# A decoder block's expert stage: blocks of 64 rows instead of 128, two tiles at a time

## The chip, the cores and the metric

The kernel runs on one core of one Trainium2 chip. The metric is device time in microseconds from start to end of one execution, as the median of several runs. The profile is one further execution, with a span from its first to its last instruction and a time of its own.

## The reference

All in float32; x is 2 x 1024 x 256. Three steps, each on the layer norm of what stands before it and added to it:

```python
x = x + attn(layernorm(x))          # causal, 16 heads of 64, rotary; relu(out @ W_o1) @ W_o2, normalised
x = x + xattn(layernorm(x), ctx)    # 16 heads of 16 over 77 context rows, masked
xf = layernorm(x).reshape(-1, 256)  # 2048 rows
val, idx = top_k(sigmoid(xf @ expert_sel.T), 4)      # 4 of 64 experts per row
gates[row, idx] = val
h = einsum('nd,kde->nke', xf, keys)                  # keys: 64 experts, 256 x 128
out = einsum('nke,kev->nv', relu(h) * gates[:, :, None], values)   # values: 64 experts, 128 x 256
x = x + out
```

The kernel computes the last step only for the four chosen experts of each row: 8192 pairs of a row and an expert.

## The kernel before

Attention and cross-attention come first and are not touched. While cross-attention ends, every row's four experts are chosen, and for each pair a place in the buffer `xs` in the chip's memory is worked out. An expert's pairs lie together, filled up to whole tiles of P = 128 rows; so `MOE_TILES` = 8192 / 128 + 64 = 128 tiles are enough whatever is chosen, and a tile belongs to one expert. `tiles_used` rounds up the counts, `owners` works out each tile's expert in eight steps (`owner`, `iota_t`, lines 1701 and 1702), and a product on TensorE lays it on all partitions as `etile` (integers) and `etile_f` (floats). POOL scatters the normalised rows to `xs` with 64 indirect DMAs; unused places keep the blank rows that 16 DMAs of SP wrote earlier.

Then comes the expert loop, 128 tiles, each engine with its own order of work written out by hand:

- SP (`load_tile`) loads a tile of `xs` into a ring of 8 (`RING`).
- TensorE (`tile_T`, line 1007) turns it with two transposes through the identity; ScalarE (`tile_in`, 1318) copies the result to `xgT`.
- ScalarE (`keys_of`, 1312 and 1313) reads the tile's expert number from `etile` into a register and copies this expert's keys, 128 x 256, from `keys`, which holds all of them, to `ksel`.
- TensorE (`tile_keys`, 1015) forms the 128 x 128 hidden values, already turned: the keys are the stationary operand, the rows move.
- VectorE (`hidden`, 1821) takes the relu into `hT`.
- TensorE (`tile_values`) reads the expert number into a register (1023) and multiplies `hT` by this expert's `vals` at a dynamic address (1025). A float32 product is two passes of weight load and matmul each.
- VectorE (`result`, 1843) copies 128 x 256 to a ring of 8 in `ysb`. Every fourth tile `destinations` (1829 to 1836) works out where each row goes.
- POOL (`scatter_rows`, 537) sends the tile's rows to `yg` with one indirect DMA; blank rows have a destination out of bounds and are dropped.

TensorE's order in turn n is transposes of tile n, keys of n-1, values of n-2:

```python
for n in range(MOE_TILES + 2):
    if n < MOE_TILES:
        tile_T(n, n, n // RING)
    if 1 <= n <= MOE_TILES:
        tile_keys(n - 1, n - 1)
    if n >= 2:
        tile_values(n - 2, n - 2)
```

After the loop SP loads `yg` back in 16 pieces, and VectorE adds each row's four results by their gates (1857).

Of the kernel before, what the change touches and what calls it, by code (L numbers as in the profile page):

```python
# [53 lines left out]
NOTES = TT * TOPK  # L54
HID = 128

MOE_TILES = BATCH * SEQ * TOPK // P + EXPERTS
RING = 8
GROUP = 4
XBUF = 3  # L60
# [48 lines left out]
def build_program(nc, t):  # L109
    ctx = ExitStack()  # L110
    with ctx:
        def sem(name):
            return ctx.enter_context(nc.semaphore(name))

        def sb_in(c, name, shape, dt=F32):
            return c.enter_context(nc.sbuf_tensor(name, shape, dt))
# [128 lines left out]
        iota_t = sb_in(m4, "iota_t", [EXPERTS, MOE_TILES])  # L245
        iota_ee = sb_in(m4, "iota_ee", [EXPERTS, P])
        iota_j = sb_in(m4, "iota_j", [P, GROUP, TOPK])
        owner = sb_in(m4, "owner", [EXPERTS, MOE_TILES])
# [7 lines left out]
        xgT = sb_in(m3, "xgT", [P, 2, KT * P])  # L256
        ksel = sb_in(m3, "ksel", [P, 4, KT * HID])
        hT = sb_in(m3, "hT", [P, 2, P])
        ysb = sb_in(m3, "ysb", [P, RING, DIM])
        etile = sb_in(m3, "etile", [P, MOE_TILES], I32)  # L260
# [35 lines left out]
        s_m = sem("s_m"); s_mv = sem("s_mv"); s_map = sem("s_map")  # L296
        s_ld = [sem(f"s_ld{i}") for i in range(RING)]
        s_t3 = sem("s_t3"); s_xg = sem("s_xg")
        s_dst = sem("s_dst"); s_dj = sem("s_dj")
        s_f1 = sem("s_f1"); s_h = sem("s_h"); s_f2 = sem("s_f2"); s_y = sem("s_y")  # L300
        s_ys = [sem(f"s_ys{i}") for i in range(RING)]
# [75 lines left out]
        def _(sp):  # L377
# [69 lines left out]

            for n in range(MOE_TILES):
                if n >= RING:
                    sp.wait_ge(s_t3, n - RING + 1)  # L450
                    sp.wait_ge(s_dst, (n - RING) // GROUP + 1)
                load_tile(n)

            sp.wait_ge(s_f2, MOE_TILES)
# [89 lines left out]
        def _(pe):  # L544
# [452 lines left out]
            counts_and_ranks(LAST)  # L997
            bases(LAST)
            pe.wait_ge(s_own, 1)
            pe.matmul(sc[:, 1, 0:MOE_TILES], iota_ee[:], owner[:], start=True, stop=True).then_inc(s_m, 1)  # L1000
            pe.wait_ge(s_map, 1)

            def tile_T(n, s, use):
                pe.wait_ge(s_ld[s % RING], use * 16 + 16)

                for k in range(KT):
                    last = pe.transpose(tb[s % 2][:, P * k:P * (k + 1)], xin[:, s % RING, P * k:P * (k + 1)], ident[:])  # L1007
                last.then_inc(s_t3, 1)

            def tile_keys(n, s):  # L1010


                pe.wait_ge(s_xg, n + 1)
                for k in range(KT):
                    last = pe.matmul(sc[:, s % 2, 0:P], ksel[:, s % 4, HID * k:HID * (k + 1)], xgT[:, s % 2, P * k:P * (k + 1)],  # L1015
                                     start=k == 0, stop=k == KT - 1)
                last.then_inc(s_f1, 1)

            def tile_values(n, s):

                if isinstance(n, int) and n == 0:
                    pe.wait_ge(s_vals, 16)
                e = pe.value_load(etile[0:1, bass.ds(n, 1)], min_val=0, max_val=EXPERTS - 1)
                pe.wait_ge(s_h, n + 1)
                pe.matmul(sc[:, 2 + s % 2, 0:DIM], hT[:, s % 2, :], vals[:, bass.ds(e, 1), :].rearrange("p o d -> p (o d)"),  # L1025
                          start=True, stop=True).then_inc(s_f2, 1)

            for n in range(MOE_TILES + 2):
                if n < MOE_TILES:
                    tile_T(n, n, n // RING)  # L1030
                if 1 <= n <= MOE_TILES:
                    tile_keys(n - 1, n - 1)
                if n >= 2:
                    tile_values(n - 2, n - 2)

        @block.scalar
        def _(act):
# [269 lines left out]

            act.wait_ge(s_map, 1)
            act.wait_ge(s_keys, 16)
            def keys_of(n, s):  # L1310

                e = act.value_load(etile[0:1, bass.ds(n, 1)], min_val=0, max_val=EXPERTS - 1)
                act.activation(ksel[:, s % 4, :], keys[:, bass.ds(e, 1), :].rearrange("p o d -> p (o d)"), ACT.Copy)  # L1313

            def tile_in(n, s):

                act.wait_ge(s_t3, n + 1)
                act.activation(xgT[:, s % 2, :], tb[s % 2][:, 0:KT * P], ACT.Copy).then_inc(s_xg, 1)  # L1318

            keys_of(0, 0)  # L1320
            with act.Fori(0, MOE_TILES // 8 - 1) as it:
                for i in range(8):
                    tile_in(it * 8 + i, i)
                    keys_of(it * 8 + (i + 1), i + 1)
            for n in range(MOE_TILES - 8, MOE_TILES):
                tile_in(n, n)
                if n + 1 < MOE_TILES:
                    keys_of(n + 1, n + 1)

            for i in range(TILES_IN):  # L1330
                act.wait_ge(s_comb, i + 1)
# [3 lines left out]
        def _(dve):  # L1335
# [320 lines left out]
            def tiles_used(k):  # L1656
                dve.wait_ge(s_cnt, k + 1)
                if rank_bank[k] is rb:
                    dve.wait_ge(s_rk, k + 1)
                then(dve.tensor_scalar(tiles_i[:, 0], counted, float(P - 1), None, ALU.add))  # L1660
                then(dve.tensor_scalar(tiles_i[:, 1], tiles_i[:, 0], P.bit_length() - 1, None, ALU.arith_shift_right))
# [148 lines left out]
                dve.wait_ge(s_md, made[0])  # L1810

            dve.wait_ge(s_m, 1)
            dve.tensor_copy(etile_f[:], sc[:, 1, 0:MOE_TILES])
            do(dve.tensor_copy(etile[:], sc[:, 1, 0:MOE_TILES]))
            dve.sem_inc(s_map, 1)
            gates()

            def hidden(n, s):

                dve.wait_ge(s_f1, n + 1)  # L1820
                dve.tensor_scalar(hT[:, s % 2, :], sc[:, s % 2, 0:P], 0.0, None, ALU.max).then_inc(s_h, 1)  # L1821

            def destinations(g):

# [14 lines left out]
            def result(n, s):  # L1839
                dve.wait_ge(s_f2, n + 1)  # L1840
                if n >= RING:
                    dve.wait_ge(s_ys[s % RING], 16 * (n // RING))
                dve.tensor_copy(ysb[:, s % RING, :], sc[:, 2 + s % 2, 0:DIM]).then_inc(s_y, 1)  # L1843

            for n in range(MOE_TILES + 1):
                if n < MOE_TILES:
                    if n % GROUP == 0:
                        destinations(n // GROUP)
                    hidden(n, n)
                if n >= 1:  # L1850
                    result(n - 1, n - 1)

            for i in range(TILES_IN):
                dve.wait_ge(s_yin[i], 16)
# [9 lines left out]
def constants():  # L1864

    inv = (1.0 / 10000.0 ** (np.arange(0, DH, 2, dtype=np.float32) / DH)).astype(np.float32)
    ang = np.arange(SEQ, dtype=np.float32)[:, None] * inv[None, :]
    cos, sin = np.cos(ang).T.astype(np.float32), np.sin(ang).T.astype(np.float32)
    bf = np.dtype("bfloat16")
    eye = np.eye(P, dtype=np.float32)  # L1870
    i = np.arange(P)
    n = np.arange(EXPERTS)
    strict, here = (n[:, None] < n[None, :]).astype(np.float32), np.eye(EXPERTS, dtype=np.float32)
    return {
        "cos": np.ascontiguousarray(np.tile(cos, (4, 1))),

        "sin": np.ascontiguousarray(np.concatenate([sin, sin, -sin, -sin])),
        "ident": eye,
        "tri_b": (i[:, None] < i[None, :]).astype(bf),
        "ones_b": np.ones((P, P), bf),  # L1880
        "tok4": (TOPK * (P * np.arange(TILES_IN)[None, :] + i[:, None])).astype(np.float32),
        "blank": np.tile(np.r_[np.zeros(DIM), ASSIGNED, -np.ones(TOPK), np.zeros(ROW - DIM - 1 - TOPK)].astype(np.float32),
                         (P, MOE_TILES // (BATCH * PAIRS), 1)),
        "place_c": np.stack([P * strict, P * (1 - here), P * here, strict + here], axis=1).astype(bf),
        "iota_j": np.tile(np.arange(TOPK, dtype=np.float32), (P, GROUP, 1)),
        "headm": (i[:, None] // DX == np.arange(HEADS // 2)[None, :]).astype(np.float32),
        "iota_t": np.tile(np.arange(MOE_TILES, dtype=np.float32), (EXPERTS, 1)),
        "iota_ee": np.tile(np.arange(EXPERTS, dtype=np.float32)[:, None], (1, P)),
        "ident_b": eye.astype(bf),
        "causal_b": np.where(i[None, :] > i[:, None], np.float32(NEG), np.float32(0)).astype(bf),  # L1890
    }
# [49 lines left out]
```

## Time and profile before

| | |
|---|---|
| median of 3 runs | 1208.54 us (1205.76 to 1209.06) |
| profiled execution: its time, its span | 1205.49 us, 1203.7 us |
| busy over the span: PE, DVE, ACT, POOL | 85%, 58%, 49%, 44% |
| the chain that ended last: PE, DVE, issue, ACT | 62%, 15%, 7%, 6% |
| POOL's scatters of results (L537) | 128, mean 987 ns |
| TensorE in the loop: L1007, L1015, L1025 | 49.7, 79.6, 81.1 us busy |

The shares are over the whole span, and stages differ: most of the span is attention. PE is TensorE's matmul, PEld its weight loads; DVE is VectorE, ACT ScalarE. A name with a q behind it (PEldq, ACTq) is the engine's sequencer, which handles registers, addresses and waits and passes the rest on. In a row, "idle before" is the engine's idle time ahead of these instructions with what ended it; "issue" means that the profile shows nothing that was waited for.

### The profile page before, as it was taken

To read this page: it belongs to the slowest core of one execution; us is meant where nothing else is said; L and a number is where in the kernel's file an instruction comes from. 1 tells how busy PE (TensorE), PEld (TensorE's weight loads), DVE (VectorE), ACT (ScalarE), POOL (GpSimd) and SP (SyncE) were. 2 spreads that over 40 slices of the span, in tenths; PEclk is the share of its full clock that TensorE was granted. 3 is DMA by queue.
4 is the path that set the end of the run, shared out by engine and by line. 5 is a ranking of instruction groups with operands and counts; after the bars stand their busy time and mean duration, and the time that the engine had idled before them with its cause. 6 is when DMAs were issued, how large, how long until landed. Compare 5 with 4: busy or idle time off the path is not lost.

```text
span 1203.7 us, 22223 instructions
## 1 busy us (share of the span) xinstructions
PE 1019.4 (85%) x6976; PEld 617.7 (51%) x6976; DVE 703.1 (58%) x1581; ACT 585.5 (49%) x1337; POOL 534.4 (44%) x470
## 2 busy tenths in 40 slices
PE   7899999997899799999999879787988609989840
PEld 4355555553554355455555535434545408878730
DVE  7755675658350656655575423665668726666648
ACT  1555655654451356565655541466555206656520
POOL 3544764455170067444764200002034765777750
PEclk9899999998899899999999999899989758999975
DMA  6012112120110220221111131070011756656427
GB/s 218 23 55 60 44 44 67 45 67 23 46 43 26 70 68 23 67 62 49 58 31 54 46 120 30 1 317 1 1 37 50 302 183 179 186 168 184 124 96 272
DMA packets 80391, 106.54 MB, mean 89 GB/s; under 512 B 12779, under 2 KB 70969, under 8 KB 79680
## 3 DMA queue, kind: packets, MB, share of 16 engines
q1 hardware_dynamic: 68800, 86.44, 22.3%
q0 software_dynamic: 9216, 17.08, 4.0%
q10 hardware_dynamic: 2304, 2.10, 0.5%
q8 instruction: 41, 0.67, 0.2%
q14 instruction: 30, 0.25, 0.1%
HBM read 84.19 MB, written 46.01 MB: 108 GB/s over the span
## 4 chain that ended last, share of the span: by engine, by line
PE 62%; DVE 15%; issue 7%; ACT 6%; DMA 5%; POOL 5%; SPq 1%; DVEq 0%; POOLq 0%; ACTq 0%
PE scores L590 12%; PE bank L628 10%; PE bank L613 8%; PE bank L556 5%; PE bank L550 4%; PE scores L762 4%; DMA yg<-ysb,dest 4%; DVE nmax L1385 3%; DVE x L1857 3%; POOL xs L515 3%; PE scores L594 2%; PE scores L1025 2%; PE bank L824 2%; PE scores L1015 2%; POOL yg L537 2%
## 5 line engine op out<-in xcount | busy, mean ns | idle before, releaser
L476 POOL TENSOR_TENSOR qk<-t 32x512 f32<-32x512 f32 x248 | 314.9, 1270 | 327.8 <-DVE t L1379 286.4
L1058 ACT ACTIVATE pt<-bank 128x512 f32<-128x512 f32 (+3 forms) x320 | 148.2, 505 | 196.7 <-PE bank L613 196.3
L1385 DVE TENSOR_REDUCE nmax<-scores 128x1 f32<-128x128 f32 (+7 forms) x256 | 183.3, 753 | 94.2 <-PE scores L594 92.1
L1050 ACT ACTIVATE probs<-scores,nmax 128x128 f32<-128x128 f32 (+7 forms) x256 | 188.1, 743 | 77.1 <-DVE nmax L1385 73.0
L613 PE MATMUL bank<-ident,probs 128*128 128x128 f32 x1152 | 167.0, 277 | 16.6 <-DVE pt L1392 9.9
L590 PE MATMUL scores<-qk 64*64 64x512 f32 (+3 forms) x1536 | 157.8, 511 | 25.9 <-ACT probs L1050 16.9
L613 PEld LDWEIGHTS bank<-ident,probs 128*128 128x128 f32 x1152 | 128.4, 141 | 59.4 <-issue 31.1
L537 POOL DMA_INDIRECT yg<-ysb,dest x128 | 126.3, 987 | 48.8 <-DVE ysb L1843 24.7
L628 PE MATMUL bank<-pt,v 128*64 128x512 f32 (+3 forms) x768 | 132.2, 494 | 0.5 <-ACT pt L1058 0.5
L550 PE MATMUL bank<-xT,wbuf 128*128 128x512 f32 x256 | 120.2, 593 | 0.8 <-ACT xT L1070 0.8
L628 PEld LDWEIGHTS bank<-pt,v 128*64 128x64 f32 x768 | 52.7, 138 | 76.0 <-issue 67.4
L590 PEld LDWEIGHTS scores<-qk 64*64 64x64 f32 x1536 | 48.5, 135 | 83.9 <-issue 83.8
L1025 PE MATMUL scores<-vals,hT 128*128 x256 | 81.1, 399 | 10.1 <-DVE hT L1821 9.8
L515 POOL DMA_INDIRECT xs<-x,slots x64 | 62.2, 972 | 50.2 <-DVE slots L1680 31.7
L1313 ACT ACTIVATE ksel<-keys 128x256 f32 x128 | 53.3, 417 | 55.7 <-issue 55.5
L1015 PE MATMUL scores<-xgT,ksel 128*128 128x128 f32 x512 | 79.6, 279 | 0.0
L1843 DVE COPY ysb<-scores 128x256 f32<-128x256 f32 x128 | 54.0, 422 | 39.8 <-DMA yg<-ysb,dest 22.4
L1404 DVE TENSOR_TENSOR oT<-bank,inv_b 128x512 f32 (+1 forms) x32 | 22.0, 686 | 90.1 <-PE bank L628 90.1
L1377 DVE TENSOR_TENSOR t<-bank,cos_t 128x512 f32<-128x512 f32 x64 | 44.1, 689 | 49.2 <-PE bank L550 47.0
L824 PE MATMUL bank<-ident,sx 128*77 128x128 f32 x256 | 44.9, 303 | 31.5 <-ACT ptx L1182 29.4
L1007 PE MATMUL bank<-ident,x 128*128 128x128 f32 x256 | 49.7, 277 | 22.9 <-DMA x<-xs 22.9
L1015 PEld LDWEIGHTS scores<-xgT,ksel 128*128 128x128 f32 x512 | 68.6, 195 | 0.5 <-ACT xgT L1318 0.4
(242 smaller groups left out, 1387.0 us busy)
## 6 DMA issues: line engine op xcount, KB each, us to landing
xs<-in_blank SPq DMA_DIRECT2D x16, 1056.0 KB, 6.5
x<-xs SPq DMA_DIRECT2D x128, 132.0 KB, 2.2
inv_b<-inv SPq DMA_DIRECT2D x64, 128.0 KB, 3.0
vals<-yg SPq DMA_DIRECT2D x16, 512.0 KB, 10.2
wbuf<-in_wqkv SPq DMA_DIRECT2D x16, 384.0 KB, 3.5
xb<-in_x SPq DMA_DIRECT2D x2, 1024.0 KB, 7.1
inv<-rsT SPq DMA_DIRECT2D x128, 1.0 KB
x<-xb SPq DMA_DIRECT2D x2, 1024.0 KB, 4.5
```

The source lines that it names most:

```text
L476: pool.tensor_tensor(qk[at:at + 32, u, PARTS[j] // 2, cols], t1[rows, j % 2], t2[rows, j % 2], ALU.add).then_inc(s_rot, 1)
L515: pool.indirect_dma_start(t["xs"], bass.IndirectOffsetOnAxis(ap=slots[:, c:c + 1], axis=0), x3[:, CHUNK * (k % XBUF) + i, :], None).then_i ...
L537: pool.indirect_dma_start(t["yg"], bass.IndirectOffsetOnAxis(ap=dest[:, s:s + 1], axis=0), ysb[:, s % RING, :], None, bounds_check=ASSIGNE ...
L550: last = pe.matmul(bank, wbuf[:, u, k, which * P:(which + 1) * P], xT[:, seq, k, HALF * half:HALF * (half + 1)], start=k == 0, stop=k == K ...
L590: last = pe.matmul(sc[64 * m:64 * (m + 1), score_bank(k, hh, c), 0:w], qk[rows, u, 0, k * P + 64 * m:k * P + 64 * (m + 1)], qk[rows, u, 1, ...
L613: last = pe.transpose(tb[idx % 2][:, P * i:P * (i + 1)], probs[:, (2 * k + hh) % PROBS, (c + i) * P:(c + i + 1) * P], ident[:])
L628: last = pe.matmul(ob[DH * hh:DH * (hh + 1), q0:HALF], v[:, u, kt, DH * hh:DH * (hh + 1)], (pt if g else pt0)[:, hh, kt, q0:HALF], start=k ...
L1015: last = pe.matmul(sc[:, s % 2, 0:P], ksel[:, s % 4, HID * k:HID * (k + 1)], xgT[:, s % 2, P * k:P * (k + 1)], start=k == 0, stop=k == KT - 1)
L1025: pe.matmul(sc[:, 2 + s % 2, 0:DIM], hT[:, s % 2, :], vals[:, bass.ds(e, 1), :].rearrange("p o d -> p (o d)"), start=True, stop=True).then ...
L1050: act.activation(probs[:, n % PROBS, 0:(k + 1) * P], scores_of(k, hh), ACT.Exp, bias=nmax[:, n:n + 1], accum_out=rs[:, n:n + 1]).then_inc( ...
L1058: act.activation(turned(k, hh, c, n), turned_bank(idx, n), ACT.Copy).then_inc(s_ev["act"], 1)
L1385: dve.tensor_reduce(nmax[:, n:n + 1], scores_of(k, hh), axis=AX, op=ALU.max, negate=True).then_inc(s_mx, 1)
```

## The change

The rows lie in blocks of 64 instead of 128 (`BLOCK`): 8192 / 64 + 64 = 192 blocks, in 96 tiles of two blocks. The two halves of a tile can belong to two experts, so all that depends on the expert is done by halves. The loop takes two tiles at a time (`DUO`), 48 turns.

In the keys' products the operands change places: the turned rows of a block, 64 columns, are stationary, and the expert's keys move; the first half's keys are read in place at a dynamic address, the second half's from ScalarE's copy `ksel`. The two halves write the lower and the upper 64 partitions. The result is not turned, so after the relu (`hid`) TensorE turns it (`hidden_T`) and VectorE copies it to `hT`. The values' products go by halves too, the second half's values from a new copy of ScalarE's, `vsel`. Evacuations, relus and results cover two tiles in one instruction. TensorE's order is now transposes of turn g, keys of g-1, values of g-3, turned relu outputs of g-2.

```diff
-MOE_TILES = BATCH * SEQ * TOPK // P + EXPERTS
+BLOCK = P // 2
+MOE_BLOCKS = BATCH * SEQ * TOPK // BLOCK + EXPERTS
+MOE_TILES = MOE_BLOCKS * BLOCK // P
+DUO = 2
+DUOS = MOE_TILES // DUO
...
# TensorE
+            def rows_in_T(g):
+                for i in range(DUO):
+                    n = DUO * g + i
+                    pe.wait_ge(s_ld[n % RING], n // RING * 16 + 16)
+                    for k in range(KT):
+                        last = pe.transpose(tb[g % 2][:, KT * P * i + P * k:KT * P * i + P * (k + 1)], xin[:, n % RING, P * k:P * (k + 1)], ident[:])
                 last.then_inc(s_t3, 1)
...
+            def first_expert(n):
+                return pe.value_load(etile[0:1, bass.ds(2 * n, 1)], min_val=0, max_val=EXPERTS - 1)
+
+            def with_keys(g):
+                if g == 0:
+                    pe.wait_ge(s_keys, 16)
+                e = [first_expert(DUO * g + i) for i in range(DUO)]
+                pe.wait_ge(s_xg, g + 1)
+                for i in range(DUO):
+                    cols = slice(HID * i, HID * (i + 1))
+                    for k in range(KT):
+                        pe.matmul(sc[0:BLOCK, g % 2, cols], xgT[:, g % 2, i, P * k:P * k + BLOCK],
+                                  keys[:, bass.ds(e[i], 1), HID * k:HID * (k + 1)].rearrange("p o d -> p (o d)"), start=k == 0, stop=k == KT - 1)
+                        last = pe.matmul(sc[BLOCK:P, g % 2, cols], xgT[:, g % 2, i, P * k + BLOCK:P * (k + 1)],
+                                         ksel[:, (DUO * g + i) % (3 * DUO), HID * k:HID * (k + 1)], start=k == 0, stop=k == KT - 1)
                 last.then_inc(s_f1, 1)
...
+            def hidden_T(g):
+                pe.wait_ge(s_h, g + 1)
+                for i in range(DUO):
+                    last = pe.transpose(ps[2 + g % 2][:, P * i:P * (i + 1)], hid[:, g % 2, i, :], ident[:])
+                last.then_inc(s_th, 1)
+
+            def with_values(g):
...
+                e = [first_expert(DUO * g + i) for i in range(DUO)]
+                pe.wait_ge(s_vs, DUO * (g + 1))
+                pe.wait_ge(s_ht, g + 1)
+                for i in range(DUO):
+                    cols = slice(DIM * i, DIM * (i + 1))
+                    pe.matmul(sc[0:BLOCK, 2 + g % 2, cols], hT[:, g % 2, i, 0:BLOCK], vals[:, bass.ds(e[i], 1), :].rearrange("p o d -> p (o d)"),
+                              start=True, stop=True)
+                    last = pe.matmul(sc[BLOCK:P, 2 + g % 2, cols], hT[:, g % 2, i, BLOCK:P], vsel[:, (DUO * g + i) % (4 * DUO), :], start=True, stop=True)
+                last.then_inc(s_f2, 1)
+
+            for g in range(DUOS + 3):
+                if g < DUOS:
+                    rows_in_T(g)
+                if 1 <= g <= DUOS:
+                    with_keys(g - 1)
+                if g >= 3:
+                    with_values(g - 3)
+                if 2 <= g <= DUOS + 1:
+                    hidden_T(g - 2)
...
# ScalarE
+            act.wait_ge(s_vals, 16)
+            def second_of(n):
+                return act.value_load(etile[0:1, bass.ds(2 * n + 1, 1)], min_val=0, max_val=EXPERTS - 1)
+
             def keys_of(n, s):
+                act.activation(ksel[:, s % (3 * DUO), :], keys[:, bass.ds(second_of(n), 1), :].rearrange("p o d -> p (o d)"), ACT.Copy)
+
+            def vals_of(n, s):
+                act.activation(vsel[:, s % (4 * DUO), :], vals[:, bass.ds(second_of(n), 1), :].rearrange("p o d -> p (o d)"), ACT.Copy).then_inc(s_vs, 1)
+
+            def rows_in(g, s):
+                act.wait_ge(s_t3, g + 1)
+                act.activation(xgT[:, s % 2].rearrange("p i n -> p (i n)"), tb[s % 2][:], ACT.Copy).then_inc(s_xg, 1)
...
+            with act.Fori(0, DUOS // 12 - 1) as it:
+                for j in range(12):
+                    rows_in(it * 12 + j, j)
+                    for i in range(DUO):
+                        keys_of(it * (12 * DUO) + (DUO * (j + 1) + i), DUO * (j + 1) + i)
+                    for i in range(DUO):
+                        vals_of(it * (12 * DUO) + (DUO * j + i), DUO * j + i)
...
# VectorE
+            for g in range(DUOS + 2):
+                if g < DUOS:
+                    hidden(g)
+                if g >= 2:
+                    result(g - 2)
+                if 1 <= g <= DUOS:
+                    hidden_turned(g - 1)
+                if g < DUOS and g % (GROUP // DUO) == 0:
+                    destinations(g // (GROUP // DUO))
```

## Rows read from the trace of the kernel before

**Rows 1.** Groups by line, the expert loop: busy us, mean ns | idle before, releasers
```profile
L537 POOL DMA_INDIRECT yg<-ysb,dest x128 | 126.3, 987 | 48.8 <-DVE ysb L1843 24.7 <-issue 24.1
L1843 DVE COPY ysb<-scores 128x256 f32<-128x256 f32 x128 | 54.0, 422 | 39.8 <-DMA yg<-ysb,dest 22.4 <-PE scores L1025 12.8
L1025 PEld LDWEIGHTS scores<-vals,hT 128*128 128x128 f32 x256 | 39.0, 192 | 14.9 <-issue 14.2
```

**Rows 2.** Timeline, POOL in the loop's middle: start us, duration us, idle before
```profile
1062.24 0.99 POOL L537 DMA_INDIRECT yg<-ysb,dest  x1 [0.30 <-issue]
```

**Rows 3.** Timeline, the first transposes and the first scatter of the loop
```profile
993.94 1.09 PE L1007 MATMUL bank<-ident,x 128*128 128x128 f32 x4 [22.93 <-DMA x<-xs]
999.78 1.00 POOL L537 DMA_INDIRECT yg<-ysb,dest  x1 [9.63 <-DVE ysb L1843]
```

**Rows 4.** Timeline, the last scatter of the loop
```profile
1164.26 0.99 POOL L537 DMA_INDIRECT yg<-ysb,dest  x1 [0.30 <-issue]
```

**Rows 5.** Timeline, TensorE's matmuls of one turn in the loop's middle
```profile
1061.16 0.38 PE L1007 MATMUL bank<-ident,x 128*128 128x128 f32 x2
1061.38 0.61 PE L1015 MATMUL scores<-xgT,ksel 128*128 128x128 f32 x4
1061.83 0.60 PE L1025 MATMUL scores<-vals,hT 128*128 x2
```

**Rows 6.** Line 1023, TensorE's sequencer: ns min/median/max, first and last start us
```profile
L1023 PEldq TENSOR_LOAD <-etile x128: 295/302/601, 996.1 to 1154.4; - x128
L1023 PEldq FUSED_REGOPS  x128: 151/151/165, 996.7 to 1154.7; - x128
L1023 PEldq SEQ_ASSERT  x128: 18/18/28, 996.9 to 1154.9; - x128
```

**Rows 7.** Line 1025, the same columns: the address of the values
```profile
L1025 PEldq FUSED_REGOPS  x128: 46/46/51, 997.1 to 1155.0; - x128
```

**Rows 8.** Timeline, TensorE's weight loads at the loop's end
```profile
1154.35 0.30 PEld L1025 LDWEIGHTS scores<-vals,hT 128*128 128x128 f32 x2 [0.23 <-issue]
1155.12 0.30 PEld L1025 LDWEIGHTS scores<-vals,hT 128*128 128x128 f32 x2 [0.47 <-issue]
```

**Rows 9.** Timeline, attention: products on 128*64 and the transposes behind them
```profile
125.94 2.37 PE L628 MATMUL bank<-pt,v 128*64 128x512 f32 x16
128.24 0.55 PE L613 MATMUL bank<-ident,probs 128*128 128x128 f32 x3
```

**Rows 10.** Line 1023 from 1061.99 to 1062.2 us
```profile
L1023 PEldq TENSOR_LOAD <-etile x1: 300/300/300, 1062.0 to 1062.0; - x1
```

**Rows 11.** Timeline, TensorE's weight loads behind that moment
```profile
1062.05 0.36 PEld L1007 LDWEIGHTS bank<-ident,x 128*128 128x128 f32 x2
1062.37 0.53 PEld L1015 LDWEIGHTS scores<-xgT,ksel 128*128 128x128 f32 x4
```

**Rows 12.** Timeline, ScalarE in the loop's middle
```profile
1061.58 0.39 ACT L1318 ACTIVATE xgT<-bank 128x256 f32<-128x256 f32 x1
1062.29 0.42 ACT L1313 ACTIVATE ksel<-keys 128x256 f32 x1 [0.33 <-issue]
```

**Rows 13.** Groups by line and shape: VectorE on 512 columns
```profile
L1729 DVE TENSOR_TENSOR x<-scores,x 128x512 f32<-128x512 f32 x2 | 1.4, 682 | 0.0
```

**Rows 14.** Timeline, ahead of the loop: the owners' product, the load of all values
```profile
970.21 0.79 PE L1000 MATMUL scores<-owner,iota_ee 64*128 64x128 f32 x2 [6.24 <-DVE owner L1702]
...
945.16 0.33 SPq L380 DMA_DIRECT2D vals<-in_vals  x1
```

**Rows 15.** DMA issues: us from issue to landing
```profile
vals<-in_vals SPq DMA_DIRECT2D x1, 25.7
```

**Rows 16.** Windows: us, PE PEld DVE ACT POOL busy, granted clock, DMA share, GB/s
```profile
702.83:706.24 3.41, 1.63 (x18) 1.33 (x15) 2.82 (x3) 1.97 (x4) 0.00 (x0) 1.00 0.00 0
993.00:996.40 3.40, 2.42 (x10) 1.94 (x11) 0.26 (x2) 1.30 (x4) 0.00 (x0) 0.50 0.95 240
999.80:1003.20 3.40, 3.40 (x26) 3.06 (x26) 2.54 (x11) 2.19 (x6) 2.34 (x3) 1.00 0.22 66
```

More of the change, by code:

```diff
@@ L999, in _ @@
             pe.wait_ge(s_own, 1)
-            pe.matmul(sc[:, 1, 0:MOE_TILES], iota_ee[:], owner[:], start=True, stop=True).then_inc(s_m, 1)
+            pe.matmul(sc[:, 1, 0:MOE_BLOCKS], iota_ee[:], owner[:], start=True, stop=True).then_inc(s_m, 1)
             pe.wait_ge(s_map, 1)
[L1003 to L1007, printed above, removed]
-                last.then_inc(s_t3, 1)
@@ L1309, in _ @@
             act.wait_ge(s_keys, 16)
+            act.wait_ge(s_vals, 16)
+            def second_of(n):
+                return act.value_load(etile[0:1, bass.ds(2 * n + 1, 1)], min_val=0, max_val=EXPERTS - 1)
             def keys_of(n, s):
[L1312 to L1328, printed above, removed]
+                act.activation(ksel[:, s % (3 * DUO), :], keys[:, bass.ds(second_of(n), 1), :].rearrange("p o d -> p (o d)"), ACT.Copy)
[5 more added lines that the diff above has]
+            for i in range(DUO):
+                keys_of(i, i)
+            with act.Fori(0, DUOS // 12 - 1) as it:
[3 more added lines that the diff above has]
+                        keys_of(it * (12 * DUO) + (DUO * (j + 1) + i), DUO * (j + 1) + i)
+                    for i in range(DUO):
+                        vals_of(it * (12 * DUO) + (DUO * j + i), DUO * j + i)
+            for g in range(DUOS - 12, DUOS):
+                rows_in(g, g)
+                for i in range(DUO):
+                    if g + 1 < DUOS:
+                        keys_of(DUO * (g + 1) + i, DUO * (g + 1) + i)
+                for i in range(DUO):
+                    vals_of(DUO * g + i, DUO * g + i)
             for i in range(TILES_IN):
@@ L1812, in _, with hidden, hidden_turned @@
             dve.wait_ge(s_m, 1)
-            dve.tensor_copy(etile_f[:], sc[:, 1, 0:MOE_TILES])
-            do(dve.tensor_copy(etile[:], sc[:, 1, 0:MOE_TILES]))
+            for h in range(2):
+                rows = slice(BLOCK * h, BLOCK * (h + 1))
+                dve.tensor_copy(etile_f[rows, :], sc[rows, 1, 0:MOE_BLOCKS].rearrange("p (n h) -> p h n", h=2)[:, h, :])
+            do(dve.tensor_copy(etile[:], sc[:, 1, 0:MOE_BLOCKS]))
             dve.sem_inc(s_map, 1)
             gates()
-            def hidden(n, s):
-                dve.wait_ge(s_f1, n + 1)
-                dve.tensor_scalar(hT[:, s % 2, :], sc[:, s % 2, 0:P], 0.0, None, ALU.max).then_inc(s_h, 1)
+            def hidden(g):
+                dve.wait_ge(s_f1, g + 1)
+                dve.tensor_scalar(hid[:, g % 2].rearrange("p i n -> p (i n)"), sc[:, g % 2, 0:DUO * HID], 0.0, None, ALU.max).then_inc(s_h, 1)
+            def hidden_turned(g):
+                dve.wait_ge(s_th, g + 1)
+                dve.tensor_copy(hT[:, g % 2].rearrange("p i n -> p (i n)"), ps[2 + g % 2][:, 0:DUO * P]).then_inc(s_ht, 1)
             def destinations(g):
@@ L1837, in destinations, with result @@
                                   ALU.add).then_inc(s_dst, 1)
[L1839 to L1851, printed above, removed]
+            def result(g):
+                dve.wait_ge(s_f2, g + 1)
+                r = DUO * g % RING
+                if DUO * g >= RING:
+                    for s in range(r, r + DUO):
+                        dve.wait_ge(s_ys[s], 16 * (DUO * g // RING))
+                dve.tensor_copy(ysb[:, r:r + DUO, :].rearrange("p i d -> p (i d)"), sc[:, 2 + g % 2, :]).then_inc(s_y, DUO)
+            for g in range(DUOS + 2):
[7 more added lines that the diff above has]
+                    destinations(g // (GROUP // DUO))
             for i in range(TILES_IN):
```

46 lines of the change are left out of this document (16 added, 30 removed).

## The prediction, made before the changed kernel ran

> **What bounds the kernel now.** I read the time per line of the expert loop first, then the chain of waits at its end, then the order of time in its middle, and last the sequencer's own instructions on TensorE, because the change doubles those. The groups of the loop show the DMA issues of POOL on top: 128 of 0.987 us [rows 1]. In the middle of the loop one follows the other with 0.30 us between, "issue", so a tile costs 0.99 + 0.30 = 1.29 us [rows 2]; 128 x 1.29 = 165.1, and from the first issue at 999.78 [rows 3] to the last one's end, 1164.26 + 0.99 = 1165.25 [rows 4], there are 165.5 us. POOL sets the pace. TensorE is close behind: the transposes of one tile start at 1061.16, its keys at 1061.38, its values at 1061.83, and 1062.26 begins the next tile [rows 5] (the last start is 1061.83 + 0.43, since the values' two passes of 256 columns take as long as four of 128): 0.22 + 0.45 + 0.43 = 1.10 us. The loop as a whole runs from 993.94 [rows 3] to 1165.25, 171.3 us; what follows (landing, reload, combination) is 38.5 us of the 1203.7 us span.
>
> TensorE also reads one expert number per tile into a register: a load of 0.302 us, a register operation of 0.151 and a check of 0.018 [rows 6], then the address of the values, 0.046 [rows 7]. At present this is nearly free: the weight loads of the values waited 14.2 us for "issue" over 128 tiles [rows 1]. At the end of the loop, where nothing is left to hide it, two values' products stand 1155.12 - 1154.35 = 0.77 us apart [rows 8]. This is what a read costs the sequencer with its address and product.
>
> **The change part by part.** A turn is two tiles; there are 48.
>
> *POOL, SP.* 96 issues instead of 128 remove 32 x 1.29 = 41.3 us from POOL: its floor is 2.58 us a turn. This is the gain on offer, and it counts only if nothing else needs more than 2.58. The loads and the blank fills shrink with it, both hidden already.
>
> *TensorE's array.* Per turn: four transposes at 0.11 = 0.44, two more for the turned relu outputs 0.22. Keys: 16 passes of 128 columns, values: 8 of 256, each on half of the array's columns. Such halves run beside each other: the 16 passes of attention's products on 128x64 (512, 384, 256 and 128 columns, two halves, two passes each: 5120 columns) took 128.24 - 125.94 = 2.30 us [rows 9], where 0.111 us per 128 columns, one at a time, would be 4.4. So keys are 16 x 0.111 / 2 = 0.89 and values 8 x 0.215 / 2 = 0.86. Sum 2.41 us a turn, against 2.20 for two tiles now.
>
> Between shapes there is a price too. The transposes after those halves start 0.07 us before the group's modelled end (125.94 + 2.37 = 128.31), where keys after transposes, same shape, start 0.16 before it (1061.16 + 0.38 = 1061.54 against 1061.38): 0.09 us a switch, two a turn. The Trainium skill (TensorEngine Tiling (Array Packing), Key Properties) says that changing the tiling mode drains the engine; it gives no price, and the trace agrees with 0.09 us. With values ahead of the transposes both half-array parts lie side by side, so it is two switches, not four. I count one, 0.1; the other falls where the array is empty.
>
> *TensorE's sequencer.* This is the term that decides. Reads per turn go from 2 to 4 (two before the keys, two before the values), and addresses from 2 to 6: each dynamic keys product (two tiles, two k) and each dynamic values product. A read alone is 0.302 + 0.151 + 0.018 plus three gaps of some 0.06 (what is left of the 0.77 after these and the address, shared over four or five gaps) = 0.65; an address 0.046 + 0.06 = 0.10. Four reads are 2.60 us and nothing on the sequencer runs beside them.
>
> How much array work hides them depends on how far the sequencer runs ahead. At 1062.0 it began a read [rows 10] while the two transposes (1062.05) and four keys' passes (1062.37) that stand before it in the program had not started [rows 11]: about seven passes ahead, with the second of the values' (1061.83 + 0.215). Now seven passes hold 0.11 + 0.22 + 0.45 + ... = 0.9 us against one read: covered. After: the second pair of reads has seven half-array passes of keys before it, 7 x 0.055 = 0.39 us against 1.3; the first pair has the last values' pass, two and four transposes, 0.75 us against 1.3. Neither is covered.
>
> So a turn is: 1.30 for two reads; 0.6 until nine of the 16 keys' passes have started (address 0.10, start 0.05, four steps of 0.11; the other addresses lie beside); 1.30; then 0.08 for a further wait, 0.15 for address and start, and 0.64 (three steps of 0.215) until seven of the 14 passes of values and transposes have started. That is 4.07; 0.1 for the switch; and some reads last up to 0.60 instead of 0.30 [rows 6], for which I add 0.03 each, 0.13: **4.3 us a turn** (an estimate; ends 3.8 and 4.6: without any limit on the run-ahead, and with reads at 0.38).
>
> *ScalarE.* Four register reads a turn instead of two, and two copies of 128x256 values beside the two of keys. From an evacuation to the copy behind a read it is 1062.29 - 1061.58 = 0.71 us [rows 12], the copy itself being shorter, so 4 x 0.71 = 2.84, with loop work some 2.95. This lies under 4.3 but over POOL's 2.58: even without TensorE's reads ScalarE would keep a part of the gain.
>
> *VectorE.* Relu of 256 columns 0.42, turned outputs 0.42 (both at the 128x256 copy's 0.422 [rows 1]), result of 512 columns 0.68 [rows 13], and half of four small operations of some 0.2 each: 1.9 us, hidden.
>
> *Ahead of the loop.* The owner's eight steps grow from 128 to 192 columns, under 1 us, and end by 970.2 [rows 14], 23 us before the loop's first transposes. ScalarE now waits for the values: sent at 945.16, 25.7 us to landing [rows 14, 15], there at 971. Both cost nothing; POOL's scatters of the rows cover them.
>
> *Sum.* 46 full turns x 4.3 = 197.8; four turns with one pair of reads at the ends, 4 x 2.15 = 8.6; first transposes, last result and two issues 3.7; the loop starts at the lower clock, as now (0.50 at 993.0, 1.00 from 999.8, [rows 16]), some 4 us: 214. Against 171.3 this is +43. The profiled execution took 1205.49, 3.05 under the median of the runs: 1208.5 + 43 = **1251 us**; alone, this case reaches from 1232 (4.0 a turn) to 1268.
>
> **The rivals.**
> 1. *The reads stay hidden (faster).* Place: TensorE's two pairs of reads; it decides from a turn under 3.4 us, where 46 x 3.4 + 6.8 + 7.7 = 171. If they cost nothing, ScalarE's 2.95 is the pace: 46 x 2.95 + 5.9 + 7.7 = 149, 22 less, 1186; at POOL's floor 2.58 it is 132, 1169. For it: reads are free now. Against: 0.77 apiece where the queue is empty, and half-array passes that empty it in half the time. 10%. Break-even between this and the forecast (reads at 0.45 with shared addresses): 1208, 7%.
> 2. *The sequencer runs further ahead.* If all of the array's work lay beside the reads, the sequencer's own work would be the turn: 2.60 + 0.60 + 0.08 + 18 products at some 0.03 (0.77 - 0.65 - 0.10) = 3.8, with slow reads 3.9: 46 x 3.9 + 7.8 + 7.7 = 195, +24, 1232. The 64-deep queue of TensorE that the Trainium skill states (TensorE: Matmul & The Clock Gate, Part 1) would make it so; the rows, with seven, speak against it. 10%.
> 3. *The clock.* The array would be busy for some 60% of a turn. Stretches with 1.63 of 3.41 us busy kept the full 2.4 GHz (granted 1.00), but at the loop's start 2.42 of 3.40 us did not lift the clock from half [rows 16]. At 1.2 GHz the array needs 4.8 us a turn, the turn some 6.0: +78 over the forecast if it held all through (1329), 1277 for a third of the loop. 12%.
> 4. *The halves don't run beside each other* at N = 128: some 1.0 us more a turn, 1297. Against: [rows 9]. 3%.
>
> **How the numbers follow.** Forecast 58%, rivals as above. A difference under 0.3% (3.6 us) can't be told from none here. Slower: 58 + 10 + 12 + 3, with little of the break-even, 0.82; the same 0.06; faster 0.12. The range of eight in ten leaves out rival 1 and its break-even below and the worst of the clock above: 1212 to 1300.
>
> **What would show it.** Right: POOL idle between pairs of issues, waiting for ysb, its pairs some 4.3 us apart; TensorE's idle put down to "issue" ahead of the first keys' and values' passes of each turn, some 0.6 and 0.9 us; register loads on TensorE 192, back to back in pairs; a loop of some 214 us. Wrong: pairs of issues at 2.6 to 3.0 us, TensorE waiting for xgT (ScalarE) or not at all; or a granted clock of 0.5 inside the loop.

## The result and the profile after

The changed kernel took 1226.06 us (median of 4 runs, 1222.58 to 1226.42) against 1207.72 for the kernel before, measured beside it: a ratio of 1.0147, interval 1.0123 to 1.0171. It is slower, by 18 us or 1.5%, where the prediction had 43 us. The profiled execution took 1225.98 us with a span of 1224.2 us, 20.5 us over the one of before.

The loop's groups, answering to [rows 1]: busy us and mean ns of one, then the idle time ahead of them and what ended it.

```profile
L544 POOL DMA_INDIRECT yg<-ysb,dest x96 | 94.5, 984 | 97.8 <-DVE ysb L1901 81.1 <-issue 16.8
L1901 DVE COPY ysb<-scores 128x512 f32<-128x512 f32 x48 | 33.2, 691 | 72.5 <-PE scores L1057 67.4 <-issue 5.1
L1360 ACT ACTIVATE xgT<-bank 128x512 f32<-128x512 f32 x48 | 28.6, 596 | 36.8 <-PE bank L1016 36.5
L1033 PEld LDWEIGHTS scores<-keys,xgT 128*64 128x64 f32 x384 | 42.1, 140 | 10.1 <-issue 10.1
L1055 PEld LDWEIGHTS scores<-vals,hT 128*64 128x64 f32 x192 | 22.5, 137 | 56.2 <-issue 49.8
```

Read from the top down, each engine waits for the next: POOL, which set the pace before, now idles 81.1 us for VectorE's result, VectorE 67.4 us for the values' products, ScalarE 36.5 us for transposes. The last row ends the search: the weight loads of the values idle 56.2 us, and 49.8 of it is "issue" (14.2 before), so nothing that the profile shows was waited for. What remains is TensorE's own sequencer, which the rows below take up.

POOL in the loop's middle, answering to [rows 2] (start us, duration us, idle before):

```profile
1063.64 0.98 POOL L544 DMA_INDIRECT yg<-ysb,dest  x1 [1.72 <-DVE ysb L1901]
1064.93 0.98 POOL L544 DMA_INDIRECT yg<-ysb,dest  x1 [0.30 <-issue]
1067.26 0.98 POOL L544 DMA_INDIRECT yg<-ysb,dest  x1 [1.34 <-DVE ysb L1901]
1068.55 0.98 POOL L544 DMA_INDIRECT yg<-ysb,dest  x1 [0.31 <-issue]
```

Inside a pair the issues follow at 1.29 us as ever; pairs stand 3.62 us apart here, 3.70 in the median. (In rows and code, "..." marks lines left out.) The loop's ends, answering to [rows 3, 4]:

```profile
997.45 2.05 PE L1016 MATMUL bank<-ident,x 128*128 128x128 f32 x8 [22.11 <-DMA x<-xs]
...
1010.91 1.00 POOL L544 DMA_INDIRECT yg<-ysb,dest  x1 [17.27 <-DVE ysb L1901]
...
1184.98 0.98 POOL L544 DMA_INDIRECT yg<-ysb,dest  x1 [0.31 <-issue]
```

The loop takes 1185.96 - 997.45 = 188.5 us against 171.3: 17.2 of the 20.5 us. It also starts 3.5 us later than in [rows 3]. That part is not the change's: the two traces already stand 4.6 us apart at 816 us, in cross-attention, whose code is the same. The variant `hid_first` below, with the changed kernel's code ahead of the loop, starts it at 993.91, and `before_two` and `before_early`, with the code of before, at 998.3 and 998.9.

TensorE's matmuls of one turn, answering to [rows 5]:

```profile
1062.23 0.60 PE L1016 MATMUL bank<-ident,x 128*128 128x128 f32 x4
1062.76 0.32 PE L1033 MATMUL scores<-keys,xgT 128*64 x1
1062.92 0.27 PE L1033 MATMUL scores<-keys,xgT 128*64 x1
1063.03 0.27 PE L1033 MATMUL scores<-keys,xgT 128*64 x1
...
1063.57 0.27 PE L1033 MATMUL scores<-keys,xgT 128*64 x1
...
1064.61 0.42 PE L1055 MATMUL scores<-vals,hT 128*64 x1 [0.76 <-issue]
...
1065.30 0.38 PE L1055 MATMUL scores<-vals,hT 128*64 x1
1065.62 0.44 PE L1043 MATMUL bank<-ident,hid 128*128 128x128 f32 x2
1065.90 0.60 PE L1016 MATMUL bank<-ident,x 128*128 128x128 f32 x4
1066.43 0.32 PE L1033 MATMUL scores<-keys,xgT 128*64 x1
```

Beside each of these rows on L1033 and L1055 stands one of L1035 or L1057, 0.01 us behind: the two halves run beside each other. The keys' passes go from 1062.76 to 1063.57 + 0.11, the values' from 1064.61 to 1065.30 + 0.215; between them the array stands idle for 0.76 us by the row (its end is modelled, the gap of starts says 0.93).

The sequencer of TensorE. First the whole loop, answering to [rows 6, 7] (ns min/median/max, first and last start):

```profile
L1021 PEldq TENSOR_LOAD <-etile x192: 297/303/583, 998.7 to 1178.7; - x192
L1021 PEldq FUSED_REGOPS  x192: 151/151/165, 999.3 to 1179.0; - x192
L1021 PEldq SEQ_ASSERT  x192: 18/18/28, 999.5 to 1179.3; - x192
```

and then single reads in the turn above, from windows of a tenth of a microsecond, answering to [rows 10]:

```profile
L1021 PEldq TENSOR_LOAD <-etile x1: 301/301/301, 1063.0 to 1063.0; - x1
...
L1021 PEldq TENSOR_LOAD <-etile x1: 302/302/302, 1063.7 to 1063.7; - x1
...
L1021 PEldq TENSOR_LOAD <-etile x1: 303/303/303, 1064.8 to 1064.8; - x1
...
L1021 PEldq TENSOR_LOAD <-etile x1: 304/304/304, 1065.4 to 1065.4; - x1
```

The reads cost what they cost before, and there are 192. They stand in pairs 0.65 us apart. Put beside the matmuls, these rows say two things. The sequencer begins the values' reads at 1063.0, when only four of 16 keys' passes have started: it is 12 passes ahead (8 to 12 in 46 of the 48 turns), not seven. And it begins the keys' reads at 1064.8, when two of the eight values' passes have started, again 12 ahead (six of values, two and four of transposes; 10 or 12 in 44 turns). So it waits for nobody; it is simply busy all the turn. The distances on the sequencer itself say the same: from 1010 us on, the values' first read starts 0.08 us after the end of the keys' last address in all 45 turns, and the keys' first address 0.06 us after the last check in all 44, whatever the array is doing. Ahead of the values' address up to 0.15 us are added in some turns, 0.02 in the mean. Over the 45 full turns the mean is: two pairs of reads at 1.31 us, from the first load to the second check; 0.63 us from there to the values' first read (four addresses and the keys' products); 0.50 us from the other pair to the next keys' read (a wait, two addresses, the products of the values and the transposes). 1.31 + 0.63 + 1.31 + 0.50 = 3.75 us, the turn.

### The profile page after: what moved, and what is told of

Same layout as the page of the kernel before. It is cut to its first block and busy times, and to the rows that moved or that the text cites. A ratio compares the mean times of both kernels' runs of the same rounds, so it can differ in the third digit from the quotient of the medians.

```text
span 1224.2 us, 23223 instructions
## 1 busy us (share of the span) xinstructions
PE 1016.1 (83%) x7392; PEld 583.7 (48%) x7392; DVE 684.7 (56%) x1438; ACT 594.2 (49%) x1321; POOL 501.8 (41%) x438
## 5 line engine op out<-in xcount | busy, mean ns | idle before, releaser
L544 POOL DMA_INDIRECT yg<-ysb,dest x96 | 94.5, 984 | 97.8 <-DVE ysb L1901 81.1
L1055 PE MATMUL scores<-vals,hT 128*64 x192 | 52.2, 395 | 38.3 <-issue 35.0
L1901 DVE COPY ysb<-scores 128x512 f32<-128x512 f32 x48 | 33.2, 691 | 72.5 <-PE scores L1057 67.4
L563 PE MATMUL bank<-wbuf,xT 128*128 128x128 f32 x512 | 63.9, 280 | 0.7 <-ACT xT L1100 0.7
L563 PEld LDWEIGHTS bank<-wbuf,xT 128*128 128x128 f32 x512 | 61.2, 196 | 1.6 <-ACT xT L1100 1.1
L557 PEld LDWEIGHTS bank<-xT,wbuf 128*128 128x128 f32 x256 | 43.9, 191 | 32.5 <-issue 32.5
L1506 DVE TENSOR_REDUCE mx<-scores 128x8 f32<-128x616 f32 x32 | 25.3, 792 | 60.0 <-PE scores L820 60.0
```

Source lines behind the costliest of these rows:

```text
L544: pool.indirect_dma_start(t["yg"], bass.IndirectOffsetOnAxis(ap=dest[:, s:s + 1], axis=0), ysb[:, s % RING, :], None, bounds_check=ASSIGNE ...
L557: last = pe.matmul(bank, wbuf[:, u, k, which * P:(which + 1) * P], xT[:, seq, k, HALF * half:HALF * (half + 1)], start=k == 0, stop=k == K ...
L563: last = pe.matmul(bank[:, P * i:P * (i + 1)], xT[:, seq, k, P * tt:P * (tt + 1)], wbuf[:, u, k, 2 * P:3 * P], start=k == 0, stop=k == KT - 1)
L1055: pe.matmul(sc[0:BLOCK, 2 + g % 2, cols], hT[:, g % 2, i, 0:BLOCK], vals[:, bass.ds(e[i], 1), :].rearrange("p o d -> p (o d)"), start=True ...
```

## The experiments

Three theories. **S**: the sequencer's own work is the turn, and the array's work lies beside it. **D** (the prediction's): the sequencer runs some seven passes ahead, so that a part of the array's work stands in the turn too (the first expectation calls it Q). **A**: another engine, ScalarE with its four reads, sets it. All ratios are to the kernel before, run beside the variant.

**The reads taken away, engine by engine.** `pe_once` keeps on TensorE the two numbers that the keys read, and uses them for the values two turns later (the expectation says three, but keys are at g-1 and values at g-3):

```diff
-                e = [first_expert(DUO * g + i) for i in range(DUO)]   # with_keys
+                e = experts[g] = [first_expert(DUO * g + i) for i in range(DUO)]
...
-                e = [first_expert(DUO * g + i) for i in range(DUO)]   # with_values
+                e = experts.pop(g)
```

> Half of TensorE's register reads taken away: the values' products take the expert numbers that the keys' products read three turns before (96 reads on TensorE instead of 192). Theory S (TensorE's sequencer sets the turn of 3.69 us: four reads of 0.65 us one after the other, and 1.1 us of addresses, waits and products): its own turn falls to some 2.4 us, and ScalarE's next limit shows, four reads at some 0.75 and an evacuation's start, 3.0 to 3.1 us; 47 turns x 0.6 less, 28 us: about 1198 us. Rival A (ScalarE already sets the turn): unchanged, 1226. Rival Q, the prediction's step (the sequencer waits until all but seven passes have started): 1.30 + 0.6 + 0.87 = 2.8 us, so also ScalarE's 3.0.

`act_once` does the same on ScalarE (8 of the 96 numbers are read again, where its loop closes):

```diff
-                act.activation(vsel[:, s % (4 * DUO), :], vals[:, bass.ds(second_of(n), 1), :]...
+                act.activation(vsel[:, s % (4 * DUO), :], vals[:, bass.ds(e, 1), :]...   # e: as keys_of(n) read it
```

> Half of ScalarE's register reads taken away: the copy of values uses the number that the copy of keys read one turn before; TensorE as in the changed kernel. Theory S: nothing, 1226 within 3 us, and ScalarE only waits longer for the transposes. Rival A: two reads of 0.75 less in 47 turns, up to 50 us less, about 1180.

`both_once` does both.

> Both at once. Theory S: TensorE's sequencer at 2.4 us and ScalarE at 2.4 to 2.8 us no longer hold the turn; what is left is POOL's 2.58 and the array's 2.41 with two switches of 0.095, 2.6 us, so a turn of 2.6 to 2.9 and a loop of 140 to 155 us: 1178 to 1193 us, under the kernel before. Then TensorE's sequencer is held up by a full queue, and the trace shows how many half-array passes it runs ahead: theory S, some twelve or more; the prediction's step, seven. Rival A: no better than ScalarE's half alone.

| kernel | median, us | ratio, interval | pairs of issues apart, median us |
|---|---|---|---|
| changed kernel | 1226.06 | 1.0147, 1.0123 to 1.0171 | 3.70 |
| `act_once` | 1223.37 | 1.0123, 1.0095 to 1.0151 | 3.66 |
| `pe_once` | 1191.01 | 0.9854, 0.9825 to 0.9882 | 2.91 |
| `both_once` | 1185.38 | 0.9816, 0.9788 to 0.9844 | 2.75 |

The loop's groups in `pe_once`, in the columns of the first fence:

```profile
L544 POOL DMA_INDIRECT yg<-ysb,dest x96 | 94.5, 984 | 61.7 <-issue 31.6 <-DVE ysb L1903 30.2
L1035 PE MATMUL scores<-keys,xgT 128*64 x384 | 53.3, 283 | 10.4 <-ACT xgT L1362 8.7 <-issue 0.8
L1057 PEld LDWEIGHTS scores<-vals,hT 128*64 128x64 f32 x192 | 25.0, 138 | 9.0 <-issue 2.4
```

Two reads less on TensorE are worth 35 us; on ScalarE, with TensorE left alone, they are worth nothing that the intervals tell apart. That settles the place, though not yet between S and D, which both had ScalarE next. S's 1198 us for `pe_once` was 7 us too high, because ScalarE's turn was put at 3.0 to 3.1. The "issue" ahead of the values falls from 49.8 to 2.4 us, and TensorE now waits 8.7 us for ScalarE's `xgT`: with TensorE's reads halved, ScalarE's four are what is late next, at 2.91 us a turn, and only then does it pay to halve these too (5.6 us; the single runs of the two kernels don't overlap). `both_once` computes everything and beats both kernels. What is left of it in its trace, one turn of TensorE:

```profile
1062.57 0.44 PE L1045 MATMUL bank<-ident,hid 128*128 128x128 f32 x2
1062.84 0.60 PE L1016 MATMUL bank<-ident,x 128*128 128x128 f32 x4
1063.37 0.32 PE L1035 MATMUL scores<-keys,xgT 128*64 x1
...
1064.30 0.38 PE L1057 MATMUL scores<-vals,hT 128*64 x1
...
1065.26 0.44 PE L1045 MATMUL bank<-ident,hid 128*128 128x128 f32 x2
```

No row here names an idle time: in this turn the array is the bound, and the turn is 1065.26 - 1062.57 = 2.69 us. The median is 2.75: in some turns the array still waits for the two reads that are left (`both_static` below).

**The array's work cut, the sequencer's left.** `after_half` and `both_half` multiply only 128 of the values' 256 columns; the other half of each result is left out. Every instruction stays.

```diff
-                    cols = slice(DIM * i, DIM * (i + 1))
-                    pe.matmul(..., vals[:, bass.ds(e[i], 1), :]...)
+                    cols = slice(DIM * i, DIM * i + P)
+                    pe.matmul(..., vals[:, bass.ds(e[i], 1), 0:P]...)      # the same for vsel
```

> The changed kernel with the values' products over 128 of the 256 columns (the other half of each result is left out): the same instructions on TensorE's sequencer, and 8 passes of 0.107 us instead of 0.215 us on the array. Theory S (the sequencer alone sets the turn, the array's work lies beside it): 1226 +-4 us, turn 3.7 us. Theory D (the forecast's: the sequencer waits until all but some seven passes have started; three steps of the values' passes stand in the turn): 3 x 0.107 = 0.32 us less a turn, 46 x 0.32 = 15 us, 1211 us, turn 3.4 us.

> The same cut (half of the values' columns left out) in the kernel that reads each expert number once on TensorE and once on ScalarE (1185 us, turn 2.75 us). If its array is the bound, 8 passes on half-arrays save 8 x 0.108 / 2 = 0.43 us of array work a turn and the turn falls until POOL's 2 x 1.29 = 2.58 us: 48 x 0.15 = 7 us less, 1178 us (1175 to 1181). If the two reads left on the sequencer or ScalarE are the bound, 1185 +-3 us.

`after_half` took 1221.9 us, ratio 1.0113 (1.0077 to 1.015), pairs 3.64 us apart; `both_half` 1175.79 us, ratio 0.9737 (0.97 to 0.9774), pairs 2.58 apart. The values' products, first in `after_half`, then in `both_half` in the loop's groups:

```profile
L1057 PE MATMUL scores<-vsel,hT 128*64 128x128 f32 x192 | 32.1, 291 | 0.0
L1055 PE MATMUL scores<-vals,hT 128*64 x192 | 31.8, 290 | 42.4 <-issue 39.7 <-DVE hT L1877 1.8 <-ACT vsel L1355 0.9
```

```profile
L1059 PE MATMUL scores<-vsel,hT 128*64 128x128 f32 x192 | 29.0, 274 | 0.0
L1057 PEld LDWEIGHTS scores<-vals,hT 128*64 128x64 f32 x192 | 22.2, 137 | 2.4 <-issue 2.4
```

In the changed kernel the row of L1055 reads:

```profile
L1055 PE MATMUL scores<-vals,hT 128*64 x192 | 52.2, 395 | 38.3 <-issue 35.0 <-DVE hT L1877 2.0 <-ACT vsel L1355 1.3
```

Where the sequencer sets the turn, the cut is worth 4 us, at the edge of the measurement, and the loop itself takes 187.7 us instead of 188.5; what the array no longer does turns up as more "issue" (39.7 us against 35.0). Where the array sets it, the same cut is worth 10 us (the loop 139.6 instead of 145.9), and the turn falls to POOL's 2 x 1.29 us. D wanted 15 us of the first, S none within 4 us. This is the run that refutes D.

**The order inside the turn.** `hid_first` puts the transposes of the relu outputs ahead of the values' products: four changes of shape a turn instead of two.

```diff
-                if g >= 3:
-                    with_values(g - 3)
                 if 2 <= g <= DUOS + 1:
                     hidden_T(g - 2)
+                if g >= 3:
+                    with_values(g - 3)
```

> The order of the two parts turned back: relu outputs' transposes ahead of the values' products, so four changes of the array's shape a turn instead of two. Theory S: the array waits more than 1 us a turn, which hides 2 x 0.095 us: 1226 within 4 us. If the array set the turn: 48 x 0.19 = 9 us more, 1235.

1222.81 us, ratio 1.0125 (1.0097 to 1.0153). The order is worth nothing here, two further switches neither: they lie in the array's idle time.

**The price of one read, in the kernel before.** `before_two` adds a second read of the same number, whose result nothing uses.

```diff
+                pe.value_load(etile[0:1, bass.ds(n, 1)], min_val=0, max_val=EXPERTS - 1)
                 e = pe.value_load(etile[0:1, bass.ds(n, 1)], min_val=0, max_val=EXPERTS - 1)
```

> The kernel before with a second, unused register read per tile in front of the first: the price of a read by itself. Theory S: two reads of 0.65, an address 0.1 and the products of a tile some 0.1, 1.5 us a tile on TensorE's sequencer, over POOL's 1.29: 126 x 0.2, 26 us more, 1234 (1225 to 1245). If reads are covered by array work as long as seven passes are queued (0.9 us against 1.3): 0.4 + 1.10 = 1.5 too at the most; if a read were nearly free: 1207.

1233.39 us, ratio 1.0199 (1.0142 to 1.0256). Two of its issues on POOL:

```profile
1062.82 0.98 POOL L537 DMA_INDIRECT yg<-ysb,dest  x1 [0.45 <-issue]
1064.30 0.98 POOL L537 DMA_INDIRECT yg<-ysb,dest  x1 [0.50 <-issue]
```

A tile takes 1.48 us here (1.49 in the mean) instead of 1.29, 127 x 0.197 = 25 us. Two reads of 0.65 and some 0.15 for the address and the products are 1.45. POOL's idle time is called "issue" though it is late by TensorE's doing, as VectorE's results wait 55.3 us for the values' products in this trace: the name only says that the profile shows nothing that was waited for. D had up to 1.5 us a tile here too, so this run prices the read and doesn't choose between S and D.

**Where the seven came from.** The prediction read "seven passes" as the reach of the sequencer. In [rows 12] ScalarE's `xgT` ends at 1061.58 + 0.39 = 1061.97, and the read of [rows 10] starts at 1062.0. In the trace of before 116 of the 128 reads start with seven passes unstarted, and 109 of 127 start 0.05 to 0.07 us after such an end. The keys' products that stand ahead of the read wait for `xgT`, and the sequencer stands with them. `before_early` tests this theory, **W**, that the sequencer stands at that wait: it reads ahead of the keys' products:

```diff
                 if n < MOE_TILES:
                     tile_T(n, n, n // RING)
+                if n >= 2:
+                    experts[n - 2] = pe.value_load(...)      # used by tile_values(n - 2)
                 if 1 <= n <= MOE_TILES:
                     tile_keys(n - 1, n - 1)
```

> The kernel before with one edit: TensorE reads the tile's expert number ahead of the keys' products instead of behind them. Theory W (a read starts late in the kernel before because the sequencer stops at the keys' wait for ScalarE's evacuation, 0.06 us after whose end 109 of 127 reads begin): the reads now begin before that end, no longer 0.06 us behind it, and further passes follow the read at once. Rival D, the prediction's step (the queue takes seven passes): the reads begin as before with about seven passes not started, one of the values' and the six of the turn before. Time for both: none, POOL's 1.29 us a tile sets the pace, 1207 within 4 us.

1209.57 us, ratio 1.0009 (0.9988 to 1.0029). One read, the relu and the evacuation near it:

```profile
L1036 PEldq TENSOR_LOAD <-etile x1: 373/373/373, 1061.6 to 1061.6; - x1
```

```profile
1061.13 0.29 DVE L1827 TENSOR_SCALAR hT<-scores 128x128 f32<-128x128 f32 x1 [0.24 <-PE scores L1017]
```

```profile
1061.78 0.38 ACT L1324 ACTIVATE xgT<-bank 128x256 f32<-128x256 f32 x1
```

The read now starts 0.58 us ahead of the end of `xgT` (116 of 127 start ahead of it), as W has it. But D's sign is there as well: 81 of 128 reads start with seven passes unstarted, the others mostly with three to six. The rows show who holds it now: the relu ends at 1061.13 + 0.29 = 1061.42, and the read starts 0.16 us later, as 65 of the 108 reads away from the loop's ends do within 0.01 us. The values' products of the tile before, which now stand ahead of the read, wait for this relu. In these 108 turns the address that stands between that wait and the read begins 0.04 us after the relu's end in 78, and in 25 others 0.08 us after the check of the read before: the sequencer was held by the relu or still at its own work. So the seven comes out of where the waits lie here too. As a count it would not have told the two apart; the 12 of the changed kernel, 16 at many first reads of `both_once`, and `after_half` do.

**No reads at all.** `both_static` is `both_once` with expert 0 for every first half, so TensorE reads nothing and works out no addresses; the choice of that half's expert is left out.

```diff
-                e = experts[g] = [first_expert(DUO * g + i) for i in range(DUO)]
+                e = experts[g] = [0] * DUO
```

> both_once without any register read on TensorE: the first half of each tile is multiplied with expert 0's keys and values, which leaves out the choice of the expert there. Theory S: in both_once the reads (1.3 us of a turn of 2.7 to 2.75) are covered, since the sequencer needs 2.4; what is left is POOL's 2.58 and the array's 2.41 + 0.19: 1185 less 0 to 7 us. If two reads still set the turn: 1.3 less on the sequencer, POOL's floor, 1176 or less.

1178.65 us, ratio 0.974 (0.9694 to 0.9785), pairs 2.66 apart. The two reads left in `both_once`, with the six addresses of a turn, still cost some 7 us, 0.1 us a turn (the loop takes 140.0 us instead of 145.9). The rows place it, first of `both_once`, then of `both_static`:

```profile
L1035 PE MATMUL scores<-keys,xgT 128*64 x384 | 53.0, 282 | 5.9 <-issue 3.0 <-ACT xgT L1364 2.7
```

```profile
L1035 PE MATMUL scores<-keys,xgT 128*64 128x128 f32 x384 | 53.3, 283 | 0.0
```

The array idles 5.9 us ahead of the keys' products, nearly all of it in nine turns. In 17 of the 43 turns of `both_once` after 1010 us the first read begins 0.3 to 1.8 us after the sequencer's last address (0.08 to 0.25 in the changed kernel), and in 15 of these 0.04 to 0.05 us after a tile of `xs` has landed, for which the transposes ahead of the read wait; the nine turns are among the 17. So it is again a wait that holds the sequencer, and two reads of 0.65 us behind it that the array's queued work doesn't always cover. (Slow loads may add to it: 19% take over 0.4 us, up to 0.71, where the median is 0.304. No run separates them.)

## Why the prediction was off

The direction and the bound held: four reads on TensorE's sequencer, not POOL, set the turn. How the array's work overlaps them did not, and the size was too large by more than a factor of two. Two thirds of the excess, 0.37 of 0.55 us a turn, come from one step.

- **The run-ahead (the failed step).** "About seven passes ahead", worked out from [rows 10, 11], was taken for a limit. It was where the sequencer stood at a wait for `xgT`. The 0.87 us put between the values' reads and the next ones ("0.08 for a further wait, 0.15 for address and start, and 0.64 until seven of the 14 passes have started") is 0.50 in the trace: the wait, the addresses and the products alone. This is rival 2, which had 10%; its turn of 3.8, with slow reads 3.9, stands against the measured 3.75, and its 1232 us against 1226. The sign that the prediction wanted of it, some 0.6 us of idle time ahead of each turn's first keys' passes, did not come: these rows (L1033) idle 1.2 us in the whole loop, while the 0.9 us ahead of the values did (0.76 in the turn above). In `both_once` 16 passes stand unstarted at the first read in 17 turns, 20 at the most. The Trainium skill (TensorE: Matmul & The Clock Gate, Part 1) states a queue 64 deep for TensorE; the traces agree in so far as they show no limit at seven. Where the queue's end lies stays open: in the first turns, at half the clock, a few reads begin only as the keys' first pass starts (at 1003.37, 0.04 us after it, with 20 passes unstarted), and no semaphore's event explains that.
- **The switch.** 0.1 us was added to the turn. It exists: from the values' last start 1065.30 + 0.215 to the transposes at 1065.62 are 0.10 us. But it falls where the array is ahead of the sequencer's next work, so it costs nothing, and `hid_first` with four of them is no slower.
- **Slow reads.** Counted at 0.13 a turn; the measured 1.31 for a pair holds them already: 2.62 instead of 2.60 + 0.13.
- **The rest of the turn.** Two reads at 1.30 were right (1.31). The keys' part, 0.6 against 0.63, was right by luck: it was worked out from the same limit, "until nine of the 16 keys' passes have started", but the trace fills it with four addresses and the products, and at its end only four passes have started. Together 0.37 + 0.10 + 0.11 - 0.03 = 0.55 us a turn were too much, 46 x 0.55 = 25 us: the loop of 214 becomes 189, and 188.5 was measured.
- **POOL, the array, ScalarE.** All three floors were right within 0.1 us, and the experiments uncovered them one behind the other: ScalarE's 2.95 (2.91 in `pe_once`), the array's 2.41 with two switches of 0.1 (2.69 in `both_once`), POOL's 2.58 (`both_half`). That the halves run beside each other is seen in the turn above; rival 4 falls. ScalarE in that turn of the changed kernel, answering to [rows 12]:

```profile
1062.86 0.60 ACT L1360 ACTIVATE xgT<-bank 128x512 f32<-128x512 f32 x1 [0.52 <-PE bank L1016]
1063.60 0.42 ACT L1351 ACTIVATE ksel<-keys 128x256 f32 x1
1064.33 0.42 ACT L1351 ACTIVATE ksel<-keys 128x256 f32 x1 [0.32 <-issue]
```

  A read with its copy is 1064.33 - 1063.60 = 0.73 us (0.71 was predicted), and in this turn ScalarE waits 0.52 us for TensorE: its reads are covered, as `act_once` shows.
- **The clock.** Windows of the loop, in the columns of [rows 16]:

```profile
1001.00:1004.50 3.50, 3.50 (x30) 2.84 (x28) 1.01 (x5) 2.41 (x7) 0.00 (x0) 0.50 0.00 0
1004.50:1010.00 5.50, 5.04 (x46) 3.56 (x42) 1.92 (x5) 4.08 (x10) 0.00 (x0) 0.82 0.34 98
1010.00:1060.00 50.00, 39.26 (x407) 26.72 (x406) 23.43 (x70) 30.35 (x68) 25.95 (x27) 1.00 0.44 133
1060.00:1100.00 40.00, 31.21 (x318) 21.28 (x320) 18.70 (x53) 24.34 (x55) 21.30 (x22) 1.00 0.45 136
```

  The granted clock is 1.00 (2.4 GHz) through the middle of the loop though the array idles in every turn: rival 3 falls. At the loop's start half the clock lasts longer than in [rows 16], where 1.00 was there from 999.8 on, and the first turns fall into it (one takes 4.98 us).
- **Ahead of the loop.** Nothing of the later start can be put down to the change; executions with the code of before differ by as much (993.94 to 998.9).
- **The range of the forecast.** It gave 1232 us for a turn of 4.0. By its own sum 4.0 gives 1237; 1232 belongs to 3.9.

## What to carry to other kernels

A number read into a register on an engine's in-order sequencer is work like any other: before a change multiplies such reads, add up the sequencer's own time of a turn (here 0.65 us a read on TensorE) and set it beside the array's and each other engine's, for the largest is the turn. Read a number once and keep the register as long as it is valid; that alone, done on both engines, turned this change from 18 us slower to 22 us faster. And where a sequencer is seen to stand some passes ahead of its array, look for the wait that stands there before calling it a limit: a constant distance in time from the end of another engine's instruction gives it away.

## What the hardware showed that was not expected

- A wait that a weight load carries holds the sequencer itself: the read behind the keys' products begins 0.06 us after the evacuation that these wait for. In `both_once` reads begin 0.04 us after the landing of a tile that the transposes ahead of them wait for. Instructions that need nothing from that wait pay for it if they stand behind it.
- The load of a register lasts 0.303 us in the median, but in the traces of these kernels 7 to 19% of the loads last over 0.4 us, and one 0.71 (in `before_two` 2% of the first loads and 19% of the second). What makes them long is open; the runs don't tell.
- Two products on halves of the array start 0.01 us apart and then keep the pace of one, also at 128 columns: eight steps of 0.11 us for 16 passes.
